# Both batches' exponentials ahead of the first denominator on ScalarE, an earlier reciprocal, six fewer wide filler matmuls and an earlier tap row

**Trace summary.** One profiled execution on the slowest core, in us unless ns is written; L12 is line 12 of the kernel. 1 busy time (PEld: TensorE's weight loads), 2 busy tenths in 40 slices (PEclk: granted clock), 3 DMA queues, 4 the chain that ended last, 5 costly groups with the idle time before them and its releaser, 6 DMA issues.

```text
span 66.8 us, 1335 instructions; the slowest of 8 cores (64.0 to 66.8 us)
## 1 busy us (share of the span) xinstructions
PE 61.5 (92%) x470; PEld 42.8 (64%) x470; DVE 39.1 (59%) x136; ACT 32.1 (48%) x97; POOL 21.9 (33%) x41
## 2 busy tenths in 40 slices
PE   5989999999997999999799999999999999997830
PEld 5879756757855999455569777773243735793510
DVE  4345459999985790032948642565699907735220
ACT  3549762998439971222745460224455173452200
POOL 1009556999985022003550252003000030116110
PEclk9999999999999999999999999999998888888755
DMA  0768899999999999999700000000000000000000
GB/s 0 207 111 189 241 334 299 292 358 335 304 373 373 324 353 324 314 343 382 304 20 0 0 0 0 0 10 0 0 0 0 0 0 0 0 0 10 0 0 20
DMA packets 2124, 9.72 MB, mean 145 GB/s; under 512 B 387, under 2 KB 1028, under 8 KB 1606
## 3 DMA queue, kind: packets, MB, share of 16 engines
q1 hardware_dynamic: 1974, 9.50, 44.2%
q10 hardware_dynamic: 144, 0.14, 0.6%
HBM read 9.60 MB, written 0.03 MB: 144 GB/s over the span
## 4 chain that ended last, share of the span: by engine, by line
PE 81%; DMA 4%; ACT 4%; DVE 3%; POOL 2%; issue 1%; DVEq 0%; POOLq 0%
PE ps_y L715 10%; PE ps_y L705 7%; PE ps_score L934 6%; DMA query<-in_query 4%; PE ps_y L953 3%; PE ps_film L705 3%; PE ps_film L934 3%; PE ps L934 3%; PE ps L799 3%; PE ps_score L754 3%; PE ps L705 3%; PE ps_att L944 2%; PE ps_q L944 2%; PE ps_score L809 2%; PE ps_w L953 2%; PE ps_q L817 2%
## 5 line engine op out<-in xcount | busy, mean ns | idle before, releaser
L715 PE MATMUL ps_y<-const-bfloat16-1.0 128*128 128x512 bf16 (+1 forms) x41 | 11.7, 341 | 0.0
L705 PE MATMUL ps_y<-const-bfloat16-1.0 128*128 128x128 bf16 x79 | 8.7, 283 | 1.1 <-PEq L1313 0.8
L705 PEld LDWEIGHTS ps_y<-const-bfloat16-1.0 128*128 128x128 bf16 x79 | 7.5, 135 | 2.0 <-issue 1.0
L1004 ACT ACT_TABLE_LOAD x5 | 6.4, 1283 | 1.2 <-PEq L1313 1.1
L1161 POOL TENSOR_TENSOR rsz<-msz,halfneg 128x1 f32<-128x1 f32 x4 | 2.3, 568 | 12.9 <-ACT junk L1128 12.9
L715 PEld LDWEIGHTS ps_y<-const-bfloat16-1.0 128*128 128x128 bf16 x41 | 5.2, 132 | 1.8 <-issue 0.9
L934 PE MATMUL ps_score<-wg,hT 128*64 128x512 f32 x16 | 4.6, 660 | 0.1
L630 DVE SCALAR_TENSOR_TENSOR sg<-th,ps_score 128x512 f32<-128x512 f32 x4 | 2.7, 685 | 3.0 <-ACT th L1118 3.0
L1118 ACT ACTIVATE th<-ps_score,rhalf 128x512 f32<-128x512 f32 x4 | 2.7, 687 | 2.8 <-PE ps_score L934 1.9
L490 DVE MATCH_REPLACE8 R<-top,R 128x512 f32<-128x512 f32 x6 | 4.0, 676 | 0.0
L486 DVE MAX8 top<-R 128x8 f32<-128x512 f32 x6 | 3.9, 680 | 0.0
(11 more groups left out here) (301 smaller groups left out, 145.8 us busy)
## 6 DMA issues: line engine op xcount, KB each, us to landing
wg<-in_wg SPq DMA_DIRECT2D x1, 2048.0 KB, 14.6
wu<-in_wu SPq DMA_DIRECT2D x1, 2048.0 KB, 21.2
wd<-in_wd SPq DMA_DIRECT2D x1, 2048.0 KB, 25.6
wpack<-in_wpack SPq DMA_DIRECT2D x1, 1076.0 KB, 8.8
rows<-in_rows SPq DMA_DIRECT2D x1, 580.0 KB, 9.4
ctxT<-in_ctxT SPq DMA_DIRECT2D x2, 192.0 KB, 4.5
ctxG<-in_ctxG SPq DMA_DIRECT2D x1, 384.0 KB, 8.8
w<-in_w SPq DMA_DIRECT2D x1, 256.0 KB, 5.3
```

The source lines that it names most:

```text
L705: mm(idle[:, 0:P], unit, unit, start=True, stop=True)
L715: mm(ps_y[:, 0:width], unit, many[:, 0:width], start=True, stop=True)
L1004: a(nothing[:, n:n + 1], ones[:, 0:1], func)
```

**Old kernel.**

| what | before |
|---|---|
| time, median of 3 runs | 68.47 us (67.91 to 68.52) |
| profiled execution: its time, span of the slowest core | 68.9 us, 66.8 us (core 7) |
| spans of the eight cores | 64.0 to 66.8 us |
| PE busy | 61.5 us, 92% |
| DVE, ACT, POOL busy | 59%, 48%, 33% |
| PE's share of the chain that ended last | 81% |
| wide fillers (L715) | 41 matmuls, 11.7 us busy |
| granted clock, core 7, 5 to 45 us | 1.00 |
| granted clock, core 7, 50 to 60 us | 0.81 |

**Task.**

```python
x = x + _L0_xattn_ref(_layernorm(x), ctx_768, mask, mask2, ...)   # x: 16 x 32 x 128, ctx: 16 x 512 x 96
x = x + _L0_attn_ref(_layernorm(x), ...)
x = x + _L0_ffn_ref(_layernorm(x), ...)                           # 8 experts, top 2

# _L0_xattn_ref, cut:
scores = einsum('bthd,bghd->bhtg', Q, K) / sqrt(32)
topv, topi = top_k(scores, 32)                     # the search
probs = softmax(topv)                              # exponentials, den
attn_mean = scattered(probs).mean(axis=1)          # over 4 heads
c_t = einsum('btg,bgd->btd', attn_mean, x_vision @ Wv)
x = layernorm(x_text) * (1 + gate * scale_in) + gate * shift_in
# s4d(x):
dC = C * (exp(dtA) - 1) / A                        # 1 / |A|^2: the reciprocal; Ga, Gb
K = 2 * einsum('dn,dnl->dl', dC, exp(dtA * l)).real
y = irfft(rfft(x) * rfft(K))[:, :32] + x * D_skip
```

**Change tried.** On ScalarE the copy of `PT` goes ahead of the exponentials, both batches' exponentials go ahead of the first denominator, and both copies of `ZT` behind it. `Gb` goes ahead of `var_in`, and `wvf` behind the first `attnT`. GpSimd forms |A|^2 first, and VectorE takes its reciprocal ahead of the search. On TensorE 17 wide fillers stand between the variances and the sums where 23 stood; the two matmuls of `negS0` and `D_skip` move from behind context to ahead of attention, and now write 32 rows; one filler moves from before `ps_fin` to behind it. The taps move to columns 384 to 511 of their bank.

```diff
@@ vector
-            v.memset(half[:], 0.5)
+            v.memset(half[:, 0:1], 0.5)
+            v.memset(half[:, 1:], 0.0)
+            v.memset(negS0[:, 1:], 0.0)
...
             v.tensor_scalar(kround[:, HIGH, :], ...)
+            dve.wait_ge(s["s4_sum"], 1)
+            v.reciprocal(inv[:], squared_A[:]).then_inc(s["s4_inv"], 1)
...
             largest(0, 0, scores(0))
-            dve.wait_ge(s["s4_sum"], 1)
-            v.reciprocal(inv[:], squared_A[:]).then_inc(s["s4_inv"], 1)
             strike(0, 0, ps_score[0][:, :])
@@ tensor
             keep_busy(2)
-            searched(1, 2, 2)
+            searched(1, 2)
...
-            searched(4, 5)
+            searched(4, 4)
             (xc matmul)
-            searched(6, 6, 2)
-            searched(7, 7)
+            searched(5, 5)
             (t1 matmuls into ps_PT)
-            searched(8, 9)
+            searched(7, 7)
             (t2 matmuls into ps_PT)
-            keep_busy(1)
+            searched(8, 9)
             (wvf matmul)
-            searched(11, 11)
             for i in range(2):
                 (transposes of Z into ps_ZT[i])
-                keep_busy(2)
+                keep_busy(1)
+            searched(12, 13)
             (sums, L799)
+            pe.wait_ge(s["s4_Gb"], 1)
+            pe.wait_ge(s["in_row0"], 16)
+            mm(ps_KT[0:T, 3 * D:], negS0[:], ident, start=True, stop=False)
+            mm(ps_KT[0:T, 3 * D:], half[:], first_row("D_skip"), start=False, stop=False)
             (attention, context)
-                mm(ps_KT[b * T:(b + 1) * T, 0:D], own_stride, ..., start=True, stop=(b > 0))
-            pe.wait_ge(s["s4_Gb"], 1)
-            pe.wait_ge(s["in_row0"], 16)
-            mm(ps_KT[0:1, 0:D], negS0[:], ident, start=False, stop=False)
-            mm(ps_KT[0:1, 0:D], half[:], first_row("D_skip"), start=False, stop=True).then_inc(s["s4_KT"], 1)
-            keep_busy(1)
+                last = mm(ps_KT[b * T:(b + 1) * T, 3 * D:], own_stride, ..., start=(b > 0), stop=True)
+            last.then_inc(s["s4_KT"], 1)
             mm(ps_fin[0:TOK, 0:2 * D], uT[:], wvf[:, 0:2 * D], ...)
+            keep_busy(1)
             (ps_KF)
-            keep_busy(1)
@@ scalar
             angles(0, LOW)
+            (Gb, moved here from behind angles(1, HIGH))
             (var_in)
...
-            exponentials(0)
             copy(PT, ps_PT)
-            turned_powers(0)
+            exponentials(0)
+            exponentials(1)
             denominator(0)
+            turned_powers(0)
             turned_powers(1)
-            exponentials(1)
-            denominator(1)
             selector(0)
+            denominator(1)
             selector(1)
+            copy(attnT[:, 0])
             copy(wvf)
+            copy(attnT[:, 1])
             (xt0, xn0)
-            for b in range(BC):
-                copy(attnT[:, b])
@@ gpsimd
+            step(g.tensor_tensor(aa[:], ...))
+            g.tensor_tensor(squared_A[:], ...).then_inc(s["s4_sum"], 1)
             pool.wait_ge(s["s4_turn"], 1)
             (kfr, ca, graw)
-            step(g.tensor_tensor(aa[:], ...))
             (kang)
-            g.tensor_tensor(squared_A[:], ...).then_inc(s["s4_sum"], 1)
             pool.wait_ge(s["s4_inv"], 1)
             (Ga)
```

More of the change, by code:

```diff
@@ L231, in perceiver_layer @@
         mean_col = sb("mean_col", [P, 1])
-        half = sb("half", [1, 1])
+        half = sb("half", [1, T])
         qbd = sb("qbd", [P, BC, H, T])
@@ L359, in perceiver_layer @@
         Gb = sb("Gb", [P, 2, NS])
-        negS0 = sb("negS0", [P, 1])
+        negS0 = sb("negS0", [P, T])
         t1 = sb("t1", [P, BASE, 2, NS])
@@ L830, in _ @@
             for b in range(BASE):
-                mm(ps_KT[b * T:(b + 1) * T, 0:D], own_stride, taps_own[:, b].rearrange("p g d -> p (g d)"), start=True, stop=(b > 0))
-            pe.wait_ge(s["s4_Gb"], 1)
-            pe.wait_ge(s["in_row0"], 16)
-            mm(ps_KT[0:1, 0:D], negS0[:], ident, start=False, stop=False)
-            mm(ps_KT[0:1, 0:D], half[:], first_row("D_skip"), start=False, stop=True).then_inc(s["s4_KT"], 1)
-            keep_busy(1)
+                last = mm(ps_KT[b * T:(b + 1) * T, 3 * D:], own_stride, taps_own[:, b].rearrange("p g d -> p (g d)"), start=(b > 0), stop=True)
+            last.then_inc(s["s4_KT"], 1)
             pe.wait_ge(s["uT_sb"], 1)
@@ L1036, in _ @@
             angles(0, LOW)
+            act.wait_ge(s["s4_G"], 1)
+            a(Gb[:, 0, :], Ga[:, 1, :], ACT.Copy)
+            a(Gb[:, 1, :], Ga[:, 0, :], ACT.Copy, scale=-1.0, accum_out=negS0[:, 0:1]).then_inc(s["s4_Gb"], 1)
             act.wait_ge(s["var_ready"], 1)
@@ L1041, in _ @@
             load_table(ACT.Exp)
-            act.wait_ge(s["s4_G"], 1)
-            a(Gb[:, 0, :], Ga[:, 1, :], ACT.Copy)
-            a(Gb[:, 1, :], Ga[:, 0, :], ACT.Copy, scale=-1.0, accum_out=negS0[:]).then_inc(s["s4_Gb"], 1)
             magnitudes(HIGH)
@@ L1072, in selector @@
                 a(headsel[:, b, :], sel_masked[:, b, :], ACT.Copy, scale=rden[:, b:b + 1]).then_inc(s["headsel_ready"], 1)
+            copy(PT[:].rearrange("p b d -> p (b d)"), ps_PT[:, :], "s4_PT", "s4_PT_sb")
             exponentials(0)
-            copy(PT[:].rearrange("p b d -> p (b d)"), ps_PT[:, :], "s4_PT", "s4_PT_sb")
+            exponentials(1)
+            denominator(0)
             turned_powers(0)
-            denominator(0)
             turned_powers(1)
-            exponentials(1)
+            selector(0)
             denominator(1)
-            selector(0)
             selector(1)
+            copy(attnT[:, 0].rearrange("p c t -> p (c t)"), ps_score[0][:, 0:GC * T], "attn_ready", "attnT_sb")
             copy(wvf[0:DV, :], ps_film[0:DV, :], "wvf_ready", "wvf_sb", scale=small[0:DV, SMALL["mod_gate"]])
+            copy(attnT[:, 1].rearrange("p c t -> p (c t)"), ps_score[1][:, 0:GC * T], "attn_ready", "attnT_sb", 2)
             act.wait_ge(s["xc_ready"], 1)
@@ L1087, in _ @@
             a(xn0[:], ps_w[0:TOK, D:2 * D], ACT.Copy, scale=rs_in[0:TOK, 3:4]).then_inc(s["xt0_ready"], 1)
-            for b in range(BC):
-                copy(attnT[:, b].rearrange("p c t -> p (c t)"), ps_score[b][:, 0:GC * T], "attn_ready", "attnT_sb", b + 1)
             copy(uT[0:DV, :], ps_q[0:DV, P:P + TOK], "u_ready", "uT_sb", BC)
-            copy(KT[:], ps_KT[:, 0:D], "s4_KT", "s4_KT_sb", scale=2.0)
+            copy(KT[:], ps_KT[:, 3 * D:], "s4_KT", "s4_KT_sb", scale=2.0)
             copy(KF[:].rearrange("p i d -> p (i d)"), ps_KF[:, 0:2 * D], "s4_KF", "s4_KF_sb")
@@ L1167, in _ @@
             powers = small[:, SMALL["powers"]][:, HIGH].unsqueeze(2).broadcast_to([P, NP_ - BASE, NS])
+            step(g.tensor_tensor(aa[:], s4[:, 0:2, :], s4[:, 0:2, :], ALU.mult))
+            g.tensor_tensor(squared_A[:], aa[:, 0, :], aa[:, 1, :], ALU.add).then_inc(s["s4_sum"], 1)
             pool.wait_ge(s["s4_turn"], 1)
@@ L1172, in _ @@
             g.tensor_tensor(graw[:, 0, :], ca[:, 0, 0, :], ca[:, 1, 1, :], ALU.add)
-            g.tensor_tensor(graw[:, 1, :], ca[:, 0, 1, :], ca[:, 1, 0, :], ALU.subtract)
-            step(g.tensor_tensor(aa[:], s4[:, 0:2, :], s4[:, 0:2, :], ALU.mult))
+            step(g.tensor_tensor(graw[:, 1, :], ca[:, 0, 1, :], ca[:, 1, 0, :], ALU.subtract))
             pool.wait_ge(s["s4_kround"], 1)
             g.tensor_tensor(kang[:, HIGH, :], kfr[:, HIGH, :], kround[:, HIGH, :], ALU.subtract).then_inc(s["s4_kang"], 1)
-            g.tensor_tensor(squared_A[:], aa[:, 0, :], aa[:, 1, :], ALU.add).then_inc(s["s4_sum"], 1)
             pool.wait_ge(s["s4_inv"], 1)
```

**Estimate beforehand.** The prediction took TensorE to bound the kernel from 11 to 30 us, except for the sums' wait on ScalarE. 68.47 - 0.7 = 67.8 us, less 0.1 us for a later clock fall, gave 67.7 us, between 67.1 and 68.5.

**Outcome.** Run time went up by 8.6%.

The changed kernel takes 74.36 us (median of 4 runs, 74.16 to 77.07) against 68.38 us for the kernel before (67.91 to 68.52): a ratio of 1.086, 95% interval 1.080 to 1.093. It is 6 us slower, and the forecast of 67.7 us was on the wrong side.

A forecast was written before the change was run, and what follows sets the result against it.

The forecast's parts named there:

- Idle time taken as free: Ahead of the sums: TensorE idles about 1.5 us waiting for the second ZT; sums still start about 0.5 us sooner.
- The rival that came true: Longer idle time before the sums, fewer fillers: clock falls for a few microseconds of matmuls, 69.3 us; slower by over 1%: 0.08.
- Fewer fillers: On TensorE up to the last product in PT: six fewer wide fillers, which took 1.33 us, helping PT be copied sooner.
- a fall of the clock that would come later: Later stages, with fewer fillers: a fall of the clock may come later, taken as 0.1 us more saved.
- The early steps: Up to the sums: PT copied about 16.6 us, 4.0 us to the second ZT's end, sums start about 0.5 us sooner.
- The step behind them: Attention to first modulation: attention starts where it did; with negS0, D_skip and a filler moved, modulation starts 0.7 us sooner.

**Why the prediction was wrong.**

**The main cause.** On ScalarE the copies of `ZT` now stand behind both batches' exponentials, so TensorE waits 1.22 or 1.23 us for them ahead of the sums where it waited 0.35 us. Behind that gap the granted clock falls from 2.4 to 1.2 GHz on some cores: on the one traced, at about 23 us, and it stayed there until 40 us; seven more of 32 core-runs have a mean clock as low. The traced core needs 72.0 us where another of the same execution, with the same gap and no fall, needs 64.6, and the slowest core is the time. With four wide fillers put into the gap and nothing else altered the kernel took 68.54 us and no core fell; with the old order of ScalarE put back it took 67.89; with the new order alone in the kernel before, 72.48 us, beside 69.29 us for the kernel before on that chip. The cause is shown from both sides. The change took 74.36 us, 1.086 of the 68.38 us of the kernel before.

**Idle time taken as free.** The prediction saw that TensorE would idle ahead of the sums, put it at 1.5 us (it was 1.22), and gave it no term, as ScalarE sets the start of the sums either way. This step failed. The wait itself costs nothing, since the sums do start sooner, but what it does to the clock afterwards costs 7.4 us on the core that falls (72.0 against 64.6 us).

**The rival that came true.** A fall of the clock behind this idle time was named as the strongest way to a slower kernel, with 69.3 us and an 8% chance of being slower by over 1%. The mechanism was right and both sizes were wrong. The fall was taken to last a few microseconds of matmuls and it lasted 17, with PE busy throughout. And the forecast doesn't reckon with eight cores of which the slowest counts: 8 of 32 core-runs fell, and all 4 runs had one.

The Trainium skill, in TensorE: Matmul & The Clock Gate, under Part 1: The HAM clock gate, says that "the default state is throttled, and activity releases the throttle", and that the activity is measured in windows which run freely and aren't reset when a kernel starts. This case's trace has the throttled level (0.50 granted) beside the full one (1.00), but that activity releases it is not plain here, with PE shown busy throughout the 17 us at 0.50. That the fall hits changing cores though all eight idle 1.22 or 1.23 us would fit the second point; no run here shows the windows themselves.

**Fewer fillers.** The prediction took six fewer wide fillers ahead of the sums for a pure gain, with a share in the risk. With 17 fillers and ScalarE's old order, so with a wait of 0.35 us, no core fell in 32 core-runs, so the thinning alone did not bring the fall. With the gap and all 23 fillers the clock still fell, in 8 of 80 core-runs over two kernels (the new order alone in the kernel before, and the changed kernel with its six fillers back), against 8 of 32 with 17. The thin fillers may raise the risk, but the numbers are too small to settle it.

The forecast also took off 0.1 us for a fall of the clock that would come later. No run shows this term. In the changed kernel's profiled execution all eight cores were granted 1.00 from 50 to 60 us, where six had 0.81 before; but with 17 fillers and ScalarE's old order all eight had 0.81 there in the traced execution, from 48 or 49 us on, which is no later than before (49 or 50 us).

**The early steps held.** `PT` was forecast to be copied near 16.6 us; on a core of the changed kernel that did not fall, and whose score matmuls began within 0.1 us of those of the core compared, it was copied at 16.66 (17.98 before). `PT` to the end of the second `ZT` was put at 4.0 us and took 3.96. The sums were to start 0.5 us sooner and started at 20.77 instead of 21.22, which is 0.45.

**The step behind them was too large.** Attention was to start where it did, and the first modulation 0.7 us sooner. On the same two cores attention started at 23.56 instead of 23.25 us: from the start of the sums it was 2.79 us, where it had been 2.03, so the two tap matmuls (`negS0`, `D_skip`), now ahead of it, cost 0.76 us and not the 0.50 that their pieces in the chain had shown behind context. There they had taken 0.62 us from start to start (27.14 to 27.76). From attention to the modulation the 0.7 us were saved as forecast, 0.69. But the modulation began at 27.70 instead of 28.08 us, 0.38 sooner, and the sum `xt` behind the convolution at 31.56 instead of 31.98. Without the fall the change would thus have been worth about 0.4 us by this estimate, or 0.6% of 68.38, which is within 1%. The changed kernel with two fillers in the gap, in which no core fell, had a ratio of 0.985 to the kernel before, interval 0.974 to 0.997, from two of its seven runs; it doesn't settle the size.

**What to carry to other kernels.**

When a reorder makes TensorE wait anew, put fillers into that very wait: here four of 0.22 us each took the kernel from 74.36 to 68.54 us, while six others placed elsewhere ahead of it left it at 73.35. Read the clock of every core over several executions before calling idle time free; with eight cores a fall on one core in four is a fall in nearly every run. And an improvement of one engine's own order (both exponentials early) has to be priced at the engine that waits for what was pushed back.

**What the runs showed of the hardware that was not expected.**

- The fall is delayed and long. In the one trace that has it, TensorE had been busy again for 1.8 us at full clock before the clock fell at 23.0 us, and it stayed at half for 17 us with PE busy in every half microsecond, through attention, context and the convolution.
- Cores with the same gap fare differently, and where it lies in the span doesn't decide it alone. In the changed kernel the core that fell was the one whose sums began last, at 21.20 us (the others 19.16 to 20.77). With the new order alone in the kernel before they began at 20.56 to 23.18 us in the traced execution, and none of its cores fell behind the gap.
- The edge lies between 0.79 us of idle time (0 of 56 core-runs) and 1.22 us (16 of 112 over three kernels). Whether falls set in abruptly or grow more frequent in between wasn't tried.
- A second, shorter fall, from 41 to 47 us (granted 0.50), was traced on one core of the kernel with four fillers in the gap (span 67.9 us) and on one of the kernel before with the new order alone (68.7 us). It came with the gap filled as well as with it open. In the comparisons the kernel before has five cores in 18 runs with spans of 67.5 to 68.2 us and a mean clock near 0.90; whether they had this fall no trace shows. Its cause is open.
